# Attention samples written out in full instead of looped, and two of the three value projections of a sample issued in the sample's own first slots

**Profiler page.** How to read it: one execution, slowest core, us unless ns; L and a number is a source line. 1 busy time by engine, 2 the same in 40 slices (tenths; PEclk the granted TensorE clock), 3 DMA queues, 4 the chain that set the end, 5 groups by cost and what they waited for, 6 DMA issues and landing times. The chain is left out here.

```text
span 3245.7 us, 61236 instructions
## 1 busy us (share of the span) xinstructions
PE 2641.1 (81%) x17584; PEld 2066.7 (64%) x17584; DVE 1497.2 (46%) x4199; ACT 1177.9 (36%) x2996; POOL 1123.5 (35%) x1180
## 2 busy tenths in 40 slices
PE   1899999999999789843555999689997648999977
PEld 1566666666666578732334888466665636999955
DVE  2567766676676400384111333376663722333333
ACT  0455555554555322211112666311211322444411
POOL 1323322332233000104774222576651165222265
PEclk9789988997899799855667999799999568999978
DMA  4654554465455053121222433211110311111123
GB/s 100 143 113 99 135 119 95 101 136 106 105 110 103 16 200 139 58 70 50 65 65 68 119 118 118 77 50 38 40 34 8 93 53 53 49 51 51 51 59 96
DMA packets 170651, 272.09 MB, mean 84 GB/s; under 512 B 36946, under 2 KB 142653, under 8 KB 165269
## 3 DMA queue, kind: packets, MB, share of 16 engines
q1 hardware_dynamic: 142806, 221.79, 27.1%
q0 software_dynamic: 27648, 47.90, 5.2%
HBM read 161.66 MB, written 107.84 MB: 83 GB/s over the span
## 5 line engine op out<-in xcount | busy, mean ns | idle before, releaser
L604 ACT ACTIVATE a_P<-a_S,a_nmax 108x171 f32<-108x171 f32 (+1 forms) x576 | 191.2, 388 | 101.7 <-DVE a_nmax L596 99.3
L596 DVE TENSOR_REDUCE a_nmax<-a_S 108x2 f32<-108x342 f32 (+1 forms) x288 | 131.7, 464 | 196.9 <-PE a_S L584 196.4
L2092 POOL DMA_INDIRECT h_rows<-e_ys,h_pst x192 | 196.3, 1022 | 57.4 <-issue 56.5
L1669 POOL DMA_INDIRECT e_xs<-e0s_xst,e0s_pst x192 | 189.4, 986 | 64.4 <-issue 64.4
L447 PE MATMUL a_A<-a_xnT,a_w_qk 96*96 96x324 f32 x512 | 164.0, 467 | 9.4 <-DVE a_q2T L547 7.4
L1884 POOL COPY e1x_w2b<-e_w 128x576 f32 x88 | 72.0, 818 | 283.5 <-PE e1x_y L1914 268.7
L402 POOL TENSOR_TENSOR a_rstd<-a_spread_v,a_half 108x6 f32<-108x6 f32 x16 | 21.3, 1334 | 417.1 <-DVE a_spread_v L396 417.1
L626 ACT COPY a_PT<-a_T 108x342 f32<-108x342 f32 (+1 forms) x288 | 118.2, 411 | 112.8 <-PE a_T L613 66.7
L339 DVE TENSOR_REDUCE a_pooled<-a_xin 84x14 f32<-84x896 f32 x128 | 136.6, 1072 | 15.0 <-DMA a_xin<-x 15.0
L1884 POOL COPY e0x_w2b<-e_w 128x192 f32 x177 | 61.4, 347 | 236.3 <-PE e0x_y L1914 234.9
L1907 DVE TENSOR_TENSOR e1x_hid<-e1x_gate,e1x_silu 128x384 f32<-128x384 f32 x88 | 49.1, 557 | 203.6 <-PE e1x_gate L1894 203.6
(11 more groups left out here) (384 smaller groups left out, 6722.1 us busy)
## 6 DMA issues: line engine op xcount, KB each, us to landing
a_xin<-x SPq DMA_DIRECT2D x32, 1176.0 KB
a_stack<-a_parts_dram SPq DMA_DIRECT2D x224, 121.5 KB, 4.2
a_parts_dram<-a_parts SPq DMA_DIRECT2D x64, 364.5 KB, 3.5
e_xs<-m_zeros SPq DMA_DIRECT2D x16, 1062.0 KB, 5.3
e0x_xb<-e_xs SPq DMA_DIRECT2D x177, 96.0 KB, 1.9
e_ys<-e0x_yo SPq DMA_DIRECT2D x177, 96.0 KB, 1.6
a_stack<-a_parts_dram SPq DMA_DIRECT2D x32, 364.5 KB, 6.3
e_xs<-m_zeros SPq DMA_DIRECT2D x16, 528.0 KB, 5.9
```

The costliest lines, as they stand in the source:

```text
L596: dve.tensor_reduce(nmax[:, u % 3, :], Sb[u % 2][0:TC, 0:2 * w].rearrange("p (e k) -> p e k", e=2), AX.X, ALU.max, negate=True).then_inc(n ...
L604: ins = act.activation(P[u % 3][:, e, KW - w:KW], Sb[u % 2][0:TC, e * w:(e + 1) * w], ACT.Exp, bias=nmax[:, u % 3, e:e + 1])
L1669: pool.indirect_dma_start(out=mx.xs, out_offset=bass.IndirectOffsetOnAxis(ap=pst[p][:, c, k:k + 1], axis=0), in_=xst[p][:, c, :], in_offse ...
L2092: pool.indirect_dma_start(out=rows[:, c, k, :], out_offset=None, in_=mx.ys, in_offset=bass.IndirectOffsetOnAxis(ap=pst[:, c, k:k + 1], axi ...
```

**Starting point.**

- time, median of 3: 3246.32 us (3245.47 to 3275.02)
- profiled execution: 3247.45 us, span 3245.7 us
- TensorE matmul, whole span: 2641.1 us busy (81%)
- VectorE, ScalarE, GpSimd, whole span: 46%, 36%, 35% busy
- mean granted TensorE clock: 0.859

**Computes.**

```python
h = tokens(x) ++ txt                                  # per sample: 324 x 192
xn = layernorm(layernorm(h)) * ln1_g + ln1_b
q, k, v = split(xn @ attn_qkv_w + attn_qkv_b)         # 12 heads of 16
ao = softmax(mask_window64(q k^T / 4)) v ; ao = ao @ attn_proj_w + attn_proj_b
q2, k2, v2 = split(xn @ ssm_qkv_w + ssm_qkv_b)        # q2, k2 = elu(.) + 1.0001
so = causal linear attention of q2, k2, v2 ; so = layernorm(so @ ssm_out_w + ssm_out_b)
x2 = x + (ao + so) @ out_w + out_b
h = h + x2 + mlp(layernorm(x2))                       # then experts, long convolution, experts
```

**Patch.** The hardware loop over the samples becomes a plain loop of the builder, so all 19 passes are straight code with constants in place of register values. Projection 12 moves from slot 22 of the sample before to slot 1 of the sample itself, projection 13 from slot 26 to slot 3, on TensorE and with its eviction on VectorE. `times_v` no longer waits at its first unit for all three value chunks, but at the first unit of each chunk for that chunk.

```diff
@@ times_v
             if r == 0:
-                pe.wait_ge(A_free[1], (AJ // 2) * (b + 1))
-                pe.wait_ge(A_free[0], (AJ // 2) * (b + 1))
                 pe.wait_ge(ones_ok, 4)
+            if g == 0:
+                j = 11 + c
+                pe.wait_ge(A_free[j % 2], (AJ // 2) * b + j // 2 + 1)
@@ pe_iteration
-                for at, js in ((12, [3, 4]), (13, [5, 6]), (18, [7, 8]), (20, [9, 10]), (22, [11, 12]), (26, [13])):
+                for at, js in ((12, [3, 4]), (13, [5, 6]), (18, [7, 8]), (20, [9, 10]), (22, [11]), (SLOTS + 1, [12]), (SLOTS + 3, [13])):
                     if n == BEFORE + at:
                         project(pe, q, js)
@@ dve_iteration
-                if n == BEFORE + 22:
-                    v_dve(dve, q, p, [11, 12])
-                if n == BEFORE + 26:
-                    v_dve(dve, q, p, [13])
+                for at, js in ((BEFORE + 22, [11]), (1, [12]), (3, [13])):
+                    if n == at:
+                        v_dve(dve, q, p, js)
@@ attention_stage
-        FIRST, LAST = 2, B - 2
-
         def iterations(eng, one):
-            for b in range(-2, FIRST):
-                one(eng, b, b % 2)
-            with eng.Fori(0, (LAST - FIRST) // 2) as i:
-                for n in range(2):
-                    one(eng, 2 * i + FIRST + n, (FIRST + n) % 2)
-            for b in range(LAST, B + 1):
+            for b in range(-2, B + 1):
                 one(eng, b, b % 2)
```

**Predicted.** The prediction took TensorE to set the pace in the attention stage, idle only at sample ends. Gains of 22, 12 and 30 us less 8 us of waiting made 56 us, so 3190 us, range 3115 to 3232.

**Outcome.** Run time went up by 2.7%.

The changed kernel takes 3344.55 us (median; 3341.08 to 3345.46) against 3249.36 us: a ratio of 1.0274, 95% interval 1.022 to 1.0328. It is slower, outside the range that was given. (3249.36 us is the median of four executions of the kernel before, 3245.47 to 3275.02 us; the 3246.32 us further up are that of the first three.)

The account below looks back on a forecast made before the run.

Parts of the forecast that it names:

- The back-edge stalls: At the loop's back edge TensorE waits about 3.7 us for nothing traced; six make 22 us, absent in straight code.
- The long stretches after back edges: Half speed lasts some 30 us after a back edge, about 10 inside a turn; shortening two of six saves 12 us.
- The moved projections help the clock: Projections arriving just after the gap at sample ends, as dense work, shorten half speed: 30 us saved, likelier than not.
- The size of the moved work: In the attention stage a moved projection keeps its size: two matmuls, 0.81 us.
- The waits for masks: At sample ends TensorE follows VectorE's masks closely: 0.5 us more waiting a sample, 8 us over 16.
- The case for slower: Without filler in slots 22 and 26 the clock falls earlier, costing 4 us a sample: 3288 us, chance 0.07.

**Why the prediction was wrong.**

The prediction summed four terms: 22 us for back-edge stalls that straight code does not have, 12 us for half-speed stretches after back edges brought down to the short kind, 30 us for moved work that would help the clock, less 8 us for longer waits for VectorE's masks. It came to 3190 us; the kernel takes 3344.55 us, a ratio of 1.0274 to the kernel before.

The main cause of the measured time: from 90 us to past the end of the attention stage TensorE spends 523 us at half speed, against 305 before. The 218 us more are 109 us of its time, and its busy time in the stage grew by 104.8 us (974.03 to 1078.79) on nearly the same number of matmuls. The 18.3 us won at the back edges are small beside it. The step of the prediction that failed is the one on the clock: two terms, 12 us for shorter stretches after back edges and 30 us for the moved work, had half speed shrink, and each half of the change alone made it grow, to 447 us (loop written out) and 403 us (work moved).

**The back-edge stalls: right, but for the count.** 18.3 us in five waits of 3.5 to 3.9 us before, none after. Six turns have five back edges between them, so the term was 18.3 us and not 22. The Trainium skill, "Runtime: NRT & Kernel Launch", section "Instruction fetch mechanics", says that a taken branch whose target is not in the current window of instructions stalls until it is fetched, and that this is one reason to unroll in full. A stall at each back edge agrees with it; that the time goes into the fetch, no run here shows. That unrolling then pays does not agree: with the loop written out and nothing else changed the kernel took 3304.33 us, 1.0132 (1.0077 to 1.0187) of the kernel before.

**The long stretches after back edges: a loss, where 12 us of gain were counted.** The prediction had read one sample end inside a turn (10 us at half speed) and one at a back edge (some 30 us, 34 in the trace), took them for two kinds, and let straight code bring the long kind down to the short one. The trace of before had a stretch of 27 us inside a turn, and four of the five back edges had one of 14 us. Written out alone, the code has 27 us at ten ends in a row and 447 us at half speed in all, 142 us more than before: about 71 us of TensorE's time lost for 18.3 us of stalls saved.

What sets the length of a stretch is only partly known. In that run two samples with the same instructions took 10 and 27 us; the clock fell 2.4 us after the first scores of the one and 0.3 us before those of the other, and rose in the patch embedding of the first, 14 us later in the output projection of the second. But where the clock falls does not decide it alone, for a third sample of the same run, with the fall at 2.4 us too, stayed down 24 us. In the ten equal samples everything repeats, at a distance of 68.3 us. Adding one projection at full speed, far from the sample's start, broke that row into stretches of 10 to 34 us, with 442 us at half speed in all and 3297.91 us, not measurably slower in spite of 23 us of work more.

The Trainium skill, "TensorE: Matmul & The Clock Gate", section "What's actually happening", says that the clock's activity monitor runs freely and is not started by the kernel, so that the point of a change depends on where in its cycle the work lands. Samples with the same instructions and stretches of 10, 24 and 27 us agree with it; no run here shows the monitor itself.

**The moved projections help the clock: wrong in sign, 30 us.** Moved with the loop kept, they cost 1.85% (3318.75 us, 403 us at half speed in place of 305). The help that was forecast does occur: at four sample ends of that run the clock was back 3 to 7 us after it fell, as the first moved projection ended. At the others it was not, with up to 41 us at half speed, and in straight code nearly every stretch lasted 24 to 34 us. In slots 1 and 3 the projections run at half speed themselves (2.86 us in place of 1.5) and put the embedding off from 12 or 13 us after the first scores to 18.5 us. That alone is not the reason: with the projections in slots 5 and 6 the embedding came as late as 18.2 us at two ends, and the clock rose in it. That kernel, with the loop written out just the same, took 3248.25 us, 0.9954 of the kernel before, with 300 us at half speed. So with straight code the slots that the work arrives in make the difference between 1.0274 and 0.9954, and the ones taken were bad ones.

**The size of the moved work: half of what it is.** The 0.81 us that were read for a projection were two records at the left edge of a window; a projection is four, 1.5 us at full speed.

**The waits for masks: right.** 31.2 us after against 19.8 us before in about a dozen ends, 0.95 us more a sample, where 0.5 us was allowed for the move. With the loop written out alone these waits already make 25.5 us, since the ends that had a back edge now wait more for masks; what the move adds is at most about 0.5 us a sample.

**The case for slower** named more half speed, but put it down to the slots that lost their work, and at 3 us a sample. It is 6.8 us a sample (109 / 16), and with those slots filled again, by the same matmuls without a reader, half speed still took 448 us, and the kernel 1.0281 of the time before. The lost work is at most a part of it.

What stays open: what sets the length of a stretch, and so why slots 5 and 6 bring the clock back sooner. In the traces the projections stand close before the embedding there; that this closeness is the reason was not tried by itself, nor were the matmuls moved without their evictions.

**What to carry to other kernels.**

Where a stage is bound by TensorE, read the granted clock of every repetition and not of one or two, and count the time at half speed: here it is 300 to 523 us beside a stage of 1100 to 1200 us, and its changes outweigh 18 us of stalls that are far easier to see. Taking away a stall, or writing a loop out, also changes the distance between the repetitions, and here another piece of work then brought the clock back; changes that were nearly free by their instructions moved the time by 1 to 3%. Work that can be moved freely is worth trying in several slots: three or four slots later made 96 us here.

**What the runs showed of the hardware.**

The clock fell to half without a long wait of TensorE: with the loop written out alone, TensorE waited three times for VectorE's masks, 0.80, 0.70 and 0.78 us within 4 us, and the clock fell 1.3 us after the last of them. In the changed kernel it then stayed at half for up to 34 us, though TensorE was shown as busy nearly all the time (37.93 of 40 us). The same code in the same kernel, at 0.87 and at 0.66 of the clock in two samples, was the plainest sign that the clock's answer is not fixed by the code alone.
